# Mixture-of-experts block: inner layer computed transposed, first-layer weights streamed per tile, last batch partly summed on TensorE

### What is the reference?

```python
h = _layernorm(x, axis=-1) * (1 + ca) + sa
x = x + ga * attention(h)      # per head: theta-shifted q, k; (q k^T * mask) / denom @ v; head norm; silu(g) * out; @ o_w
h = _layernorm(x, axis=-1) * (1 + cb) + sb
# the experts, for x of (tokens, 128), E = 8, inner width 256
logits = x @ gate_w.T
mult, sel = _sparse_mixer_top2(logits, 0.01)
dense_w = jnp.zeros((T, E), x.dtype).at[rows, sel].set(mult)
h1 = jnp.einsum('th,eih->eti', x, w1)
h3 = jnp.einsum('th,eih->eti', x, w3)
act = jax.nn.silu(h1) * h3
y = jnp.einsum('eti,ehi->eth', act, w2)
out = jnp.einsum('eth,te->th', y, dense_w)
x = x + gb * out
```

### What does the change do?

The first expert product is turned round: the expert's w13 columns are stationary, in four blocks of 128, and the transposed rows of the tile move, so that the result comes out transposed and feeds the product with w2 as it is. The two transposes and the ScalarE copy behind them go away, and the pipeline of a tile has one step less of its own. w13 no longer lies whole in SBUF: SyncE loads the 256 KB of each tile's expert from DRAM into a ring of six buffers. Each scattered row carries its token number. For the last group, VectorE builds one-hot matrices from these numbers, and TensorE sums its results straight from SBUF: for two of the four token blocks from all 15 tiles, for the other two from the last two tiles only, whose results aren't stored any more; GpSimd gathers only those two blocks (4 indirect DMAs in place of 8) from the 13 stored tiles. The sum of the rotated halves of q and k moves from GpSimd to VectorE. The head's squares move from VectorE to ScalarE, and VectorE multiplies the raw output by the gate, so that GpSimd has one product less between its power and its output.

```diff
-CLEAR_PARTS = 3
-ROW = D + 1
+CLEAR_PARTS = 2
+ROW = D + 2
...
+LAG, WEIGHTS, ACTS = 3, 6, 3
 STEPS = ENTRY[-1] + 4
+OWN = FIRST_TILE[-1]
+STORED = NT - 2
...
-        w13_sb = sb("w13_sb", [P, E, 2 * I])
+        w13_sb = sb("w13_sb", [P, WEIGHTS, 2 * I])
...
+        half_tokens = [buffer.rearrange("p (n m) -> p n m", n=SEQ * HG // (2 * P))
+                       for buffer in (probs[:].rearrange("p h m -> p (h m)"), q_heads[:].rearrange("p h m -> p (h m)"))]
+
+        def own_half(k):
+
+            return half_tokens[(k - OWN) // 8][:, (k - OWN) % 8, :]
+
+        own_whole = [outT[:].rearrange("p g m -> p (g m)"), k_rows[:].rearrange("p t m -> p (t m)")]
...
+            weights_asked = [0]
+
+            def load_weights(end):
+
+                for k in range(weights_asked[0], end):
+                    if k in FIRST_TILE:
+                        sp.wait_ge(dest_ready, FIRST_TILE.index(k) + 1)
+                    if k >= WEIGHTS:
+                        sp.wait_ge(h_full, k - WEIGHTS + 1)
+                    expert = sp.value_load(tile_expert[0:1, k:k + 1], min_val=0, max_val=E - 1)
+                    sp.dma_start(w13_sb[:, k % WEIGHTS, :], w13[:, bass.ds(expert, 1), :].rearrange("p o c -> p (o c)"))\
+                      .then_inc(weights_loaded[k % WEIGHTS], 16)
+                weights_asked[0] = end
+
             def store(g):
...
-            sp.dma_start(w13_sb[:], w13).then_inc(experts_loaded, 16)
...
+            late_rows = results[LAST][(STORED - OWN) * P:(NT - OWN) * P, :]
+            w = (NT - STORED) * D // 2
+            sp.dma_start(late_rows.rearrange("(p k) d -> p (k d)", p=P).rearrange("p (a w) -> p a w", a=2),
+                         zero_row[:, 0:w].unsqueeze(1).to_broadcast([P, 2, w])).then_inc(late_results_cleared, 16)
+            load_weights(6)
+            load_tiles(0)
+            load_tiles(1)
+            load_tiles(2)
+            load_weights(7)
             load_x(3)
             clear(3)
+            load_weights(13)
             store_results(0)
+            load_weights(15)
             load_x(4)
...
             store(6)
-            for t in range(T):
-                sp.wait_ge(last_out_ready, t + 1)
+            sp.wait_ge(last_out_ready, 1)
+            sp.dma_start(out_rows[B - 1][:, 2:T, :], x1[:, B - 1, 2:T, :]).then_inc(out_stored, 16)
+            for t in range(2):
+                sp.wait_ge(last_out_ready, t + 2)
                 sp.dma_start(out_rows[B - 1][:, t, :], x1[:, B - 1, t, :]).then_inc(out_stored, 16)
-            sp.wait_ge(out_stored, 16 * (B - 1 + T))
...
                         pe.wait_ge(dest_ready, FIRST_TILE.index(k) + 1)
-                    for ready, value in tileT_free:
-                        pe.wait_ge(ready, value)
+                    if k:
+                        pe.wait_ge(xT_ready, k)
                     pe.transpose(tileT_bank[:, 0:P], tile_rows[:, place_of(k), 0:D], ident).then_inc(xT_full, 1)
...
+                    pe.wait_ge(weights_loaded[k % WEIGHTS], 16 * (k // WEIGHTS + 1))
                     if k >= 2:
                         pe.wait_ge(act_ready, k - 1)
                     next_h[0] = k + 1
-                    pe.matmul(h_bank[k % 2][:], xT[:, k % 2, :],
-                              w13_sb[:, bass.ds(tile_experts[k % 4], 1), :].rearrange("p o c -> p (o c)"),
-                              start=True, stop=True).then_inc(h_full, 1)
+                    for n in range(2 * IH):
+                        last = pe.matmul(h_bank[k % 2][:, n * P:(n + 1) * P],
+                                         w13_sb[:, k % WEIGHTS, n * P:(n + 1) * P],
+                                         xT[:, k % 2, :], start=True, stop=True)
+                    last.then_inc(h_full, 1)
                     if step in TILE_OF:
                         load_expert(k + 1)
-                if step - 2 in TILE_OF:
-                    k = TILE_OF[step - 2]
+                if step - LAG in TILE_OF:
+                    k = TILE_OF[step - LAG]
                     pe.wait_ge(act_ready, k + 1)
-
-                    if apart(step):
-                        pe.wait_ge(reader(f"oproj{T - 1}"), read_at(B - 1, f"oproj{T - 1}"))
-                        pe.wait_ge(actT_ready, k)
-                    else:
-                        for ready, value in tileT_free:
-                            pe.wait_ge(ready, value)
-                        tileT_free[:] = [(actT_ready, k + 1)]
-                    ps = apart_bank if apart(step) else tileT_bank
-                    for n in range(IH):
-                        last = pe.transpose(ps[:, n * P:(n + 1) * P], act_sb[:, k % 2, n * P:(n + 1) * P], ident)
-                    last.then_inc(actT_full, 1)
-                if step - 3 in TILE_OF:
-                    k = TILE_OF[step - 3]
-                    pe.wait_ge(actT_ready, k + 1)
                     if k:
                         pe.wait_ge(y_ready, k)
                     for n in range(IH):
-                        last = pe.matmul(y_bank[:, 0:D], actT[:, k % 2, n * P:(n + 1) * P],
+                        last = pe.matmul(y_bank[:, 0:D], act_sb[:, k % ACTS, n * P:(n + 1) * P],
                                          w2_sb[:, bass.ds(tile_experts[k % 4], 1), n, :].rearrange("p o d -> p (o d)"),
                                          start=(n == 0), stop=(n == IH - 1))
                     last.then_inc(y_full, 1)
+
+            def sum_half(k):
+
+                if k == OWN:
+                    pe.wait_ge(ranks_read, LAST + 1)
+                pe.wait_ge(own_ready, k - OWN + 1)
+                pe.wait_ge(y_ready, k + 1)
+                for t in range(2, T):
+                    pe.matmul(out_bank[:, t * D:(t + 1) * D], own_half(k)[:, (t - 2) * P:(t - 1) * P],
+                              y_rows[:, place_of(k), :], start=(k == OWN and t == 2), stop=True, skip_group_check=True)
+
+            def sum_whole(k):
+
+                pe.wait_ge(own_ready, k - OWN + 1)
+                pe.wait_ge(y_ready, k + 1)
+                for t in range(T):
+                    last = pe.matmul(out_bank[:, t * D:(t + 1) * D], own_whole[k - STORED][:, t * P:(t + 1) * P],
+                                     y_rows[:, place_of(k), :], start=False, stop=True, skip_group_check=True)
+                last.then_inc(summed, 1)
 
...
+                stored = iter(range(OWN, STORED))
                 for step in range(TAIL_STEP + RANK_AT, STEPS):
                     tile_step(step)
+                    if step >= STEPS - 3:
+                        for _ in range(2):
+                            sum_half(next(stored))
+                for k in stored:
+                    sum_half(k)
+                for k in range(STORED, NT):
+                    sum_whole(k)
...
-                   .then_inc(read, 1)
+                    act.wait_ge(products_ready, i * T + t - 1)
+                ps = bank(i, f"raw{t}")[:].rearrange("p (h c) -> p h c", h=NH)[:, :, 0:VC]
+                if i * T + t:
+                    act.wait_ge(head_var_ready, i * T + t)
+                act.activation(raw_sq[:], ps, ACT.Square).then_inc(squares_ready, 1)
+                act.copy(raw[:, t % 2], ps).then_inc(read, 1)
 
...
-                if step - 2 in TILE_OF:
-                    k = TILE_OF[step - 2]
-                    act.wait_ge(actT_full, k + 1)
-                    if k >= 2:
-                        act.wait_ge(y_full, k - 1)
-                    act.copy(actT[:, k % 2, :], (apart_bank if apart(step) else tileT_bank)[:, 0:I]).then_inc(actT_ready, 1)
-                if step - 3 in TILE_OF:
-                    k = TILE_OF[step - 3]
+                if step - LAG in TILE_OF:
+                    k = TILE_OF[step - LAG]
                     c = CHUNK_OF[k]
                     act.wait_ge(y_full, k + 1)
                     if k == CHUNKS[c][1] and c >= RING:
                         act.wait_ge(*stored(c - RING))
                     at = place_of(k)
-                    act.activation(y_rows[:, at, :], y_bank[:, 0:D], ACT.Copy, scale=tile_rows[:, at, D:ROW])\
+                    act.activation(y_rows[:, at, :], y_bank[:, 0:D], ACT.Copy, scale=tile_rows[:, at, D:D + 1])\
                        .then_inc(y_ready, 1)
...
+            def add_rotated(i, n):
+
+                if i > 0:
+                    dve.wait_ge(out_full, i * T)
+                to, a, b, last = ((qT, q_cos, q_sin, "qrot"), (kT, k_cos, k_sin, "krot"))[n]
+                dve.wait_ge(reader(last), read_at(i, last))
+                dve.tensor_tensor(to[:], a[:], b[:], ALU.add).then_inc(qk_ready, 1)
+
...
 
             def head_variance(i, t):
 
-                dve.wait_ge(reader(f"raw{t}"), read_at(i, f"raw{t}"))
-                if t or i > 0:
-                    dve.wait_ge(head_var_ready, i * T + t)
-                dve.tensor_tensor(raw_sq[:], raw[:, t % 2], raw[:, t % 2], ALU.mult).then_inc(norm_step, 1)
-                dve.wait_ge(norm_step, i * (T * NORM_STEPS) + t * NORM_STEPS + 1)
```

(147 more changed lines are left out.)

24 lines of the change are left out of this document (8 added, 16 removed).

### Where does the old version spend its time?

One profiled execution on the slowest core, in us unless ns is written; L12 is line 12 of the kernel. 1 busy time (PEld: TensorE's weight loads), 2 busy tenths in 40 slices (PEclk: granted clock), 3 DMA queues, 4 the chain that ended last, 5 costly groups with the idle time before them and its releaser, 6 DMA issues.

```text
span 560.1 us, 11009 instructions
## 1 busy us (share of the span) xinstructions
PE 498.6 (89%) x3395; PEld 315.4 (56%) x3395; DVE 313.3 (56%) x1046; ACT 251.8 (45%) x699; POOL 323.5 (58%) x305
## 2 busy tenths in 40 slices
PE   4999998889998998998989998999899988999930
PEld 2466565545664666565645665566566656666620
DVE  4465587366645875665548745564477533533322
ACT  2403511363446335414563457347633465667620
POOL 3338638823562477788524765625657884772752
PEclk9999999999999999999999999999999998999985
DMA  6380121230002000131110201311031124454331
GB/s 213 90 336 0 41 90 56 55 127 2 1 25 89 25 29 25 51 99 34 36 32 8 71 20 38 96 45 43 0 81 39 35 73 118 109 161 133 96 101 42
DMA packets 42437, 38.75 MB, mean 69 GB/s; under 512 B 3472, under 2 KB 37392, under 8 KB 42128
## 3 DMA queue, kind: packets, MB, share of 16 engines
q1 hardware_dynamic: 38288, 29.64, 17.2%
q0 software_dynamic: 4096, 8.43, 5.2%
HBM read 18.70 MB, written 19.35 MB: 68 GB/s over the span
## 4 chain that ended last, share of the span: by engine, by line
PE 60%; POOL 15%; issue 8%; DVE 6%; ACT 6%; DMA 3%; POOLq 0%; ACTq 0%; DVEq 0%
PE bank L484 11%; PE bank L610 10%; PE bank L636 6%; PE bank L514 4%; POOL head_rstd L1468 4%; POOL rows L1485 4%; PE bank L443 4%; POOL y_back L1505 3%; PE bank L653 3%; PE bank L508 3%; PE bank L628 3%; PE bank L467 3%; PE bank L529 2%; ACT q_heads L807 2%; PE bank L545 2%
## 5 line engine op out<-in xcount | busy, mean ns | idle before, releaser
L1468 POOL TENSOR_TENSOR head_rstd<-head_var,minus_half 128x16 f32<-128x16 f32 x32 | 93.2, 2912 | 119.9 <-DVE head_var L1092 119.8
L1077 DVE TENSOR_TENSOR probs<-bank,tab 128x512 f32<-128x512 f32 x128 | 82.4, 686 | 42.6 <-PE bank L514 22.3
L610 PE MATMUL bank<-w_sb,xT 128*128 x198 | 102.9, 601 | 0.0
L1254 DVE TENSOR_TENSOR act_sb<-silu_h,bank 128x256 f32<-128x256 f32 x99 | 41.3, 418 | 81.4 <-ACT silu_h L894 76.2
L484 PE MATMUL bank<-q_heads,kT 32*128 32x512 f32 x256 | 83.8, 638 | 0.7 <-ACT k_rows L821 0.3
L1505 POOL DMA_INDIRECT y_back<-results,dest x64 | 61.8, 966 | 39.0 <-DMA results<-y_rows 20.3
L1485 POOL DMA_INDIRECT rows<-h_rows,dest x64 | 62.9, 982 | 22.5 <-issue 18.7
L636 PE MATMUL bank<-w_sb,actT 128*128 x396 | 62.7, 281 | 0.7 <-ACT y_rows L908 0.7
L894 ACT ACTIVATE silu_h<-bank 128x256 f32<-128x256 f32 x99 | 38.0, 384 | 51.0 <-PE bank L610 50.9
L628 PEld LDWEIGHTS bank<-tab,act_sb 128*128 128x128 f32 x198 | 26.1, 141 | 59.8 <-issue 41.5
L636 PEld LDWEIGHTS bank<-w_sb,actT 128*128 128x128 f32 x396 | 52.4, 192 | 2.0 <-issue 1.2
(11 more groups left out here) (150 smaller groups left out, 845.0 us busy)
## 6 DMA issues: line engine op xcount, KB each, us to landing
tile_rows<-rows SPq DMA_DIRECT2D x15, 322.5 KB, 3.8
results<-y_rows SPq DMA_DIRECT2D x15, 320.0 KB, 2.6
rows<-y_back SPq DMA_DIRECT2D x3, 1483.5 KB, 6.2
x_sb<-in_x SPq DMA_DIRECT2D x8, 256.0 KB
w_sb<-in_w SPq DMA_DIRECT2D x1, 2048.0 KB, 11.8
rows<-y_back SPq DMA_DIRECT2D x2, 967.5 KB, 6.2
out<-x SPq DMA_DIRECT2D x7, 256.0 KB, 2.7
tile_rows<-rows SPq DMA_DIRECT2D x6, 258.0 KB, 3.5
```

Of the source, the lines that this page charges most:

```text
L610: pe.matmul(h_bank[k % 2][:], xT[:, k % 2, :], w13_sb[:, bass.ds(tile_experts[k % 4], 1), :].rearrange("p o c -> p (o c)"), start=True, st ...
L1077: dve.tensor_tensor(probs[:, g * HG:(g + 1) * HG, :], bank(i, f"score{t}{g}")[:].rearrange("p (h m) -> p h m", h=HG), causal.unsqueeze(1). ...
L1254: dve.tensor_tensor(act_sb[:, k % 2, :], silu_h[:, k % 2, :], h_bank[k % 2][:, I:2 * I], ALU.mult).then_inc(act_ready, 1)
L1468: pool.tensor_tensor(head_rstd[:], head_var[:, t % 2], minus_half[:], ALU.pow).then_inc(pool_norm_step, 1)
```

### How long did it take before?

| | before |
|---|---|
| median of three runs | 562.73 us |
| the profiled execution's own time | 561.91 us |
| its span in the profile | 560.1 us |
| PE busy | 498.6 us (89%) |
| PEld busy | 315.4 us (56%) |
| VectorE (DVE) busy | 313.3 us (56%) |
| ScalarE (ACT) busy | 251.8 us (45%) |
| GpSimd (POOL) busy | 323.5 us (58%) |
| DMA, moved over the span | 38.75 MB, mean 69 GB/s |
| chain that ended last | PE 60%, POOL 15%, issue 8%, DVE 6%, ACT 6%, DMA 3% |

### What happened to the run time?

The kernel now needs 3.6% less time.

The change makes the kernel faster: 543.3 us median (542.25 to 544.77, four runs) against 563.79 us, a ratio of 0.9636 with a 95% interval of 0.9596 to 0.9677. The profiled span fell from 560.1 to 540.5 us, by 19.6 us.

What follows compares the result with a forecast made beforehand. TensorE was taken to bound the kernel, busy for 89% of the span. From 562.7 us, 18 less for the tiles, 4 more for DMA crowding and 7 less at the end gave about 541 us, between 530 and 555 us.

Steps and rivals of the forecast that it cites:

- 18 us less by turning the product round: In TensorE's expert tiles: each takes 1.46 us, 0.18 us less, 18 us over 99 tiles if TensorE stays the limit.
- 4 us more for crowded DMA engines in the tail: In the tail: 256 KB per tile adds about 175 GB/s, the DMA share passes 1, taking back some 4 us.
- 7 us less at the end: At the end: four gathers less save 5 us, starting earlier about 3 us, one-hot products cost about 1 us.
- The moves between engines gain a few us, and late weight loads in the attention stretch cost as much: In the attention stretch: work moved off GpSimd shortens waits by a few us; late weight loads cost about as much.
- the forecast's route to a slower kernel: SyncE's queue and crowded DMA: some 45 tail tiles wait 0.5 us, attention loses 6; about 569 us; slower had chance 0.08.

### Why was the prediction right, and where its terms were off?

The forecast was 541 us, 530 to 555 us, faster; measured were 543.3 us against 563.8 us. It added three terms: 18 us less by turning the product round, 4 us more for crowded DMA engines in the tail, and 7 us less at the end. That the sum came so near is in part luck: the crowding cost 9.5 us, 5.5 us more than forecast, and the other parts gave 18.8, 2.6 and 7.9 us where 18, nothing and 7 us were forecast, 4.3 us more.

The main cause of the result is the turned first product of the experts, which spares TensorE two transposes per tile. A kernel with this alone, with w13 whole in SBUF and tile k taking the w13 of expert k modulo 8 in place of its own, took 548.34 us against 567.63 us, a ratio of 0.966 (0.9597 to 0.9722). That is 3.4% of the time (19.3 us), where the whole change saves 3.6% (20.5 us). The other parts, together, nearly cancel. A chain of kernels, all at a granted clock of 1.00 in the attention stretch and 0.95 to 1.00 in the tail, shows the parts (profiled us). The third leaves out the choice of the expert too: it is a measure of the loads' cost and no usable kernel.

| kernel | up to the last transpose of the attention's output | tail of tiles | end | span |
|---|---|---|---|---|
| before | 444.8 | 93.5 | 21.8 | 560.1 |
| before, with the moves between engines | 442.6 | 93.1 | 21.8 | 557.5 |
| after, with w13 kept in SBUF, expert k modulo 8 for tile k | 430.5 | 86.4 | 14.0 | 530.9 |
| after | 430.7 | 95.9 | 13.9 | 540.5 |

**A tile 0.18 us cheaper, 18 us over 99 tiles: right.** It was reasoned that four products of 128 columns take about 0.90 us where one of 512 took 0.86 us, and that 0.22 us of transposes go. The trace shows 0.91 us and a tile of 1.47 us in place of 1.64 us. From the second to the third row of the table the attention stretch and the tail lose 12.1 and 6.7 us, 18.8 us together, with the one-hot work already in the tail.

The four short products take little more than the same number of records with hardly anything to move: their eight records take 0.91 us, and in the kernel before a run of eight records with only 8 moving columns, and a weight load of 128 columns each, took 0.85 us, 0.106 us each. The moving columns come to nearly the same: the one product of 512 columns took 0.86 us in two records, 0.107 us for 128 columns of one. So which of the two paces the short products isn't shown.

```profile
286.43 0.85 PE bank L560 x8
```

The Trainium skill, "TensorE: Matmul & The Clock Gate", section "LDWEIGHTS (loading the stationary operand)", gives the time of a weight load as the number of columns over 1.2, in ns; for 128 columns that is an estimate of 0.107 us. The trace agrees in the pace, 0.106 us a record; a single record of a weight load lasts 0.19 us there and overlaps the next. By that rule narrower moving operands would have made these products hardly cheaper.

**The moves between engines gain a few us, and late weight loads in the attention stretch cost as much: half right.** The moves alone, without the turned product, gained 2.6 us of the span, 2.2 us of them in the attention stretch; TensorE's waits for the gated output went from 7.1 to 2.3 us. But the loads cost nothing there: with them the stretch is 430.7 us, without them 430.5 us.

**The crowded DMA engines take back 4 us in the tail: the mechanism was right, the size was the miss.** The sum of shares (0.54 at 149 GB/s, and 175 GB/s more) was taken to a share of more than 1, and the kernel after has this:

```profile
480.00:500.00 20.00, 17.34 (x152) 16.76 (x151) 6.95 (x18) 10.55 (x35) 11.40 (x12) 1.00 0.99 307
```

It costs 9.5 us in the profiled executions: the tail was 86.4 us with w13 kept in SBUF and 95.9 us with a load per tile. (By the ratios of the whole times it is 11 us, by runs at an equal mean clock 7 us, each more than the 4 us forecast.) That is more than the 6.7 us gained in the tail, so the tail grew. With the same 99 loads in the same order, all but the first six cut to 32 KB, it was 87.9 us. So the bytes are the main cause, and not the waits in SyncE's queue, which were the forecast's route to a slower kernel. In whole times at an equal mean clock of 0.980 this is less sharp: 544.8 us with the full loads, 540.2 and 539.7 us with the thin ones, 537.7 us with none. No wait for its weights is in the list of TensorE's waits; it waits for the chain between groups of tiles: scatter, tile load, store, gather. Where this chain released TensorE first in the tail, it read as follows, in the kernel before and then in the kernel after:

```profile
457.39 2.28 DMA rows<-h_rows,dest
...
459.68 2.91 DMA tile_rows<-rows
...
462.97 1.78 PE bank L610 x2
```

```profile
442.38 3.54 DMA rows<-h_rows,dest
...
445.94 3.89 DMA tile_rows<-rows
...
450.35 1.71 PE bank L688 x8
```

Landing of the scatter and the tile load took 5.2 us before and 7.4 us after. TensorE came to this point with its tiles done earlier and waited 6.6 us for it, against 2.5 us before:

```profile
PE bank L677 <- DMA tile_rows<-rows: 8.5, 2, 6.6
```

Not all of that is the loads': without them the wait at this point is still 4.9 us, since the cheaper tiles bring TensorE there sooner than GpSimd's scatters are out. Of the 9.5 us, 6.5 us are idle time of TensorE and 3.0 us a longer busy time for the same 662 records. The busy time goes with the granted clock, 0.95 in this tail and 0.98 without the loads: after the long wait it stood at 0.50 (the lower level, 1.2 GHz) from 448 to 454 us. Without the loads it fell there too, but was back at 1.00 from 452 us, and with them from 456 us. The Trainium skill, "DMA: Bandwidth & Descriptors", section "Latency and other measured facts", says that the HBM's latency grows from 0.2 us on average to 2 us at high load and is the main part of a DMA's fixed cost. The trace agrees in direction: the median store of 320 KB lands after 4.2 us in this tail and after 2.6 us without the loads. Whether the HBM or the busy DMA engines, at a share of 0.99, stretch it, no run here shows.

**The end is 7 us shorter: right in size, not in its path.** It is 13.9 us in place of 21.8 us, and 21.9 us again in a kernel without the one-hot sums, where GpSimd gathers all four token blocks. The forecast had the one-hot products run beside the gathers at a cost of about 1 us. In fact they are the path: TensorE spends 4.02 + 1.80 us on them after the last tile's product, and VectorE's first sum follows at 532.1 us. The last gather is issued at 531.05 us, and its kind lands after a median of 2.5 us, so at about 533.6 us; the sum that needs it starts at 534.16 us without a wait. So the two paths end within about 0.6 us of each other. How much of the gain comes from fewer gathers and how much from starting them sooner wasn't tried apart. GpSimd's last issue and VectorE's sum, from the timeline and the chain of the kernel after:

```profile
531.05 0.94 POOL L1623 DMA_INDIRECT y_back<-results,dest  x1 [0.30 <-issue]
```

```profile
534.16 0.21 DVE y_sum L1533
```

### What carries over to other kernels?

Where TensorE is full, making the weights stationary so that a product comes out in the layout that the next one wants can pay although the product itself gets no cheaper: it is the transposes that go. Before weights are moved from SBUF to a stream, look at the DMA share of the busiest stage, not of the whole span; here a mean of 69 GB/s over the span hid a stretch of the tail at a share of 0.54, and streaming cost 9.5 us in the tail and nothing elsewhere. A wait that the trace gives to the tile rows can have its cause in another stream that shares the engines, and cutting that stream's bytes while keeping its issues tells the two apart.

### What was not expected of the hardware?

The granted clock differs between executions of one kernel enough to hide a term of 5 us. Of twelve executions of the kernel before in one session, those with a mean clock of 0.977 to 0.980 took 562.3 to 564.7 us, and those with 0.969 to 0.974 took 566.3 to 568.6 us. In the kernel with the turned product alone the clock fell to the lower level (1.2 GHz) at about 100 us:

```profile
96.00:100.00 4.00, 1.55 (x12) 1.36 (x12) 1.76 (x6) 0.39 (x1) 3.84 (x4) 0.98 0.53 141
100.00:104.00 4.00, 3.44 (x14) 2.92 (x14) 0.42 (x2) 2.02 (x5) 3.92 (x4) 0.50 0.44 123
```

TensorE had been busy for 1.55 of the 4 us before. The kernel before idled there even more in its profiled execution, and kept the upper level (2.4 GHz):

```profile
96.00:100.00 4.00, 0.98 (x7) 0.58 (x7) 1.32 (x5) 0.37 (x1) 3.77 (x5) 1.00 0.81 214
100.00:104.00 4.00, 3.89 (x55) 3.41 (x56) 0.42 (x2) 2.33 (x6) 3.84 (x4) 1.00 0.13 33
```

What decides between the two wasn't tried. All four profiled executions of kernels that had the moves between engines and the turned product kept the upper level up to the tail; both with the turned product and without the moves lost it for some us. If that is more than chance, the moves are worth more beside the turned product than the 2.6 us that they gave the profiled execution of the kernel before; there their ratio, 0.9914 (0.9872 to 0.9956), says 4.9 us, so the profile's 2.6 us may be low as well.
